# A tanh recurrence rewritten as one equation of second order: no state of speed, no products with the identity

## Chip, cores and metric

The kernel runs on one core of a Trainium2 chip. The metric is the device time of one execution in microseconds (us), lower is better.

## What is computed

A decoder of twelve sublayers on x of shape (4, 512, 256); after each sublayer the sum with x is layer-normalised. Everything is float32. The change lies inside the first sublayer, a causal self attention that is followed by a small recurrence and a feed-forward part. Cut to what matters:

```
attn = attention(layernorm(x)) @ out_w + out_b
x    = x + attn
xs   = layernorm(x); vs = 0
repeat 8 times:                      # DT = 0.1
    u  = tanh(attn @ w_ctx + xs @ w_x + b_inl)
    vs = vs + DT * (u - xs - vs)
    xs = xs + DT * vs
x = x + xs
x = x + gelu(layernorm(x) @ ff_w1 + ff_b1) @ ff_w2 + ff_b2
```

The first two terms inside the tanh do not change from step to step: `attn @ w_ctx + b_inl` is computed once and is called the drive. Only `xs @ w_x` is multiplied anew in each of the 8 steps.

## The kernel before

The program is a row of stages with a barrier of all engines between any two. A stage is written as one list of instructions per engine, in the order in which that engine executes them, and semaphores connect the lists. No scheduler moves anything: the order on each engine is that of the Python code, and an engine that waits at one instruction holds everything behind it.

The stage in question is `recurrence_stage` (L1590 to L1660). It is called once, from `l0_attn` (L1572). Its data stand turned, features on the partitions: for each batch b, a tile of 128 partitions x 2 blocks of features x 512 tokens, that is 128x1024 float32. A **turn** is one step s for one batch b; there are 8 x 4 = 32 turns, in the order of s, then b. Batch b has banks 2b and 2b+1 of PSUM, so the four batches fill all eight.

In each turn there is this work:

- TensorE multiplies the state by `w_x`: 4 products of 128x128 by 128x512 (L1614). In float32 each product is executed as two passes of 512 columns, so a turn has 8 records of MATMUL in the trace.
- The drive is added. For batches 0 and 2 (`under(b)`) TensorE does it, with 2 products of the drive with the identity (4 passes, L1608) in the same accumulation; for batches 1 and 3 VectorE adds it (`add_drive`, L1628).
- ScalarE takes the tanh: out of PSUM for batches 0 and 2 (L1656), in place in SBUF for 1 and 3 (L1660).
- VectorE does `speed` (L1635 in the first step, L1638 after it), `state` (L1640) and, except in the last step, `rest` (L1644), the part of the next speed that needs no tanh.

`add_drive(i + 1)` stands ahead of the updates of turn i in VectorE's list, so that ScalarE has its input early. The next stage (`out_norm_stage`, called with `turn_back`) transposes the final state back and adds it out of PSUM to `total` (L1581, 16 instructions of 128x256), then normalises.

## Time and profile before

| what | value |
|---|---|
| median of 3 runs | 6522.18 us (6514.44 to 6531.85) |
| the profiled execution, its own time | 6520.27 us |
| span of its instructions | 6518.5 us |
| the recurrence stage in it | 429.07 to 572.70 us |
| first instruction of the next stage | 573.18 us |
| instructions in the span | 87980 |

How to read the profile: PE is TensorE's matmul, PEld its load of weights, DVE VectorE, ACT ScalarE, POOL GpSimd. A busy share over the whole span is an average over stages with different limits, so the stretches of the one stage are what counts here. Matmuls are pipelined: the duration of one MATMUL record is longer than the distance from its start to the next start, and it is the distance that tells the rate. The same holds for VectorE, whose instruction can start a little before the record of the one ahead of it has ended.

### The profile page before, as it was taken

What the parts mean: (1) busy time and instruction counts of PE and PEld (TensorE: products, weight loads), DVE (VectorE), ACT (ScalarE), POOL (GpSimd) and SP (SyncE); (2) the same over time, 40 slices, a digit from 0 to 9 for tenths busy, and PEclk for the clock granted to TensorE, in tenths of its full rate; (3) what the DMA queues carried; (4) which work ended last, traced back from release to release, by engine and by line L of the source; (5) the groups of instructions that cost most, each with busy time, mean ns of one, the idle gap of its engine ahead of it and who ended that gap; (6) DMA issues with size and microseconds to landing.
All of it is one profiled execution on the core that took longest, in us unless ns stands there. A gap on an engine that the chain in (4) does not pass through costs nothing. (4 is left out here: it accounts for less than half of the span.)

```text
span 6518.5 us, 87980 instructions
## 1 busy us (share of the span) xinstructions
PE 4949.7 (76%) x28696; PEld 2644.0 (41%) x28751; DVE 4054.7 (62%) x13645; ACT 3212.1 (49%) x4800; POOL 2525.0 (39%) x1306
## 2 busy tenths in 40 slices
PE   3888899999568677667677666669855858888877
PEld 2444533333224344444444444446632532333325
DVE  3556344444535599999999999822352556666642
ACT  1532022222125499899899888812112413555551
POOL 1000155545310389889889877720111031000000
PEclk8999999999769688778777766679977978999988
DMA  5300100000043111101001100030015313231200
GB/s 114 42 1 0 34 11 3 9 1 1 5 78 41 59 31 32 34 24 35 27 24 28 30 14 14 9 88 1 1 24 89 46 39 70 41 61 31 41 11 27
DMA packets 174713, 206.76 MB, mean 32 GB/s; under 512 B 48804, under 2 KB 156076, under 8 KB 171436
## 3 DMA queue, kind: packets, MB, share of 16 engines
q1 hardware_dynamic: 150268, 160.56, 10.9%
q10 hardware_dynamic: 23984, 40.54, 4.2%
q8 instruction: 230, 3.77, 0.3%
q14 instruction: 231, 1.89, 0.1%
HBM read 144.68 MB, written 55.49 MB: 31 GB/s over the span
## 5 line engine op out<-in xcount | busy, mean ns | idle before, releaser
L1281 DVE MAX8 l_candidates<-psum 128x8 f32<-128x95 f32 (+1 forms) x4352 | 888.0, 248 | 132.1 <-PE psum L1095 131.3
L1108 PE MATMUL psum<-ident,l_probs 128*128 128x128 f32 (+1 forms) x3328 | 655.3, 354 | 369.6 <-ACT l_probsT L1198 342.2
L1011 POOL TENSOR_TENSOR l_below<-l_exps,l_signs 128x1601 f32<-128x1601 f32 x256 | 801.1, 3129 | 302.8 <-ACT l_signs L1214 296.7
L1018 POOL TENSOR_TENSOR l_probs<-l_exps,l_kept_signs 128x1601 f32<-128x1601 f32 x256 | 801.6, 3131 | 1.9 <-ACT l_kept_signs L1221 1.9
L1108 PEld LDWEIGHTS psum<-ident,l_probs 128*128 128x128 f32 (+1 forms) x3328 | 505.6, 183 | 556.4 <-ACT l_probsT L1198 442.9
L3910 ACT ACTIVATE l_ring<-psum 128x512 f32<-128x512 f32 (+1 forms) x832 | 468.1, 596 | 312.3 <-PE psum L3849 311.5
L3989 DVE TENSOR_REDUCE l_maxima<-psum 128x2 f32<-128x800 f32 (+1 forms) x512 | 481.3, 986 | 153.7 <-PE psum L3815 152.3
L1969 POOL TENSOR_TENSOR l_sums<-l_sums,l_ring 128x1024 f32<-128x1024 f32 x192 | 450.9, 2349 | 285.0 <-ACT l_ring L2087 283.4
L1095 PE MATMUL psum<-l_ks,l_qs 96*128 96x512 bf16 (+1 forms) x1024 | 318.9, 453 | 269.1 <-ACT l_exps L1241 268.1
L2087 ACT ACTIVATE l_ring<-psum 128x1024 f32<-128x1024 f32 (+1 forms) x208 | 213.0, 1024 | 611.5 <-PE psum L2049 611.5
L1241 ACT ACTIVATE l_exps<-psum,l_negmax 128x1601 f32<-128x1601 f32 x256 | 408.7, 1596 | 148.0 <-DVE l_negmax L1273 146.4
L1290 DVE MAX8 l_next_best<-l_below 128x8 f32<-128x1608 f32 x256 | 467.7, 1827 | 9.7 <-POOL l_below L1011 9.4
L1198 ACT ACTIVATE l_probsT<-psum 128x1024 f32<-128x1024 f32 (+1 forms) x512 | 434.9, 849 | 6.9 <-PE psum L1108 6.9
L1214 ACT ACTIVATE l_signs<-l_exps,l_edge_exp 128x1601 bf16<-128x1601 f32 x256 | 418.5, 1635 | 8.4
L1221 ACT ACTIVATE l_kept_signs<-l_exps,l_bound 128x1601 bf16<-128x1601 f32 x256 | 414.4, 1619 | 1.4 <-POOL l_probs L1018 1.4
L2628 ACT ACTIVATE l_ring<-psum 128x512 f32<-128x512 f32 (+1 forms) x480 | 260.9, 567 | 290.1 <-PE psum L2581 284.0
L2674 DVE TENSOR_REDUCE l_maxima<-psum 128x4 f32<-128x1024 f32 (+4 forms) x260 | 268.0, 1057 | 192.3 <-PE psum L2543 186.0
L2149 DVE TENSOR_REDUCE l_maxima<-psum 128x2 f32<-128x802 f32 (+1 forms) x256 | 244.7, 987 | 227.9 <-PE psum L2015 226.0
L3849 PE MATMUL psum<-l_qs,l_ks 99*128 99x512 bf16 (+1 forms) x832 | 314.8, 404 | 77.3 <-ACT l_ring L3910 33.5
L3815 PE MATMUL psum<-l_ks,l_qs 96*128 96x400 bf16 (+1 forms) x1024 | 283.7, 361 | 51.2 <-DVE l_recip L3993 22.5
L1310 DVE MATCH_REPLACE8 l_candidates<-l_first,l_candidates 128x34 f32<-128x34 f32 (+4 forms) x1536 | 320.6, 209 | 0.3
L1095 PEld LDWEIGHTS psum<-l_ks,l_qs 96*128 96x128 bf16 x1024 | 97.8, 116 | 459.1 <-ACT l_exps L1241 225.2
(603 smaller groups left out, 9190.3 us busy)
## 6 DMA issues: line engine op xcount, KB each, us to landing
l_ks<-l_k_parts SPq DMA_DIRECT2D x384, 50.0 KB, 2.0
l_ks<-l_k_parts SPq DMA_DIRECT2D x96, 200.1 KB, 7.0
l_k_parts<-l_parts SPq DMA_DIRECT2D x144, 128.0 KB
l_ks<-l_k_parts ACTq DMA_DIRECT2D x54, 256.0 KB, 8.6
l_q_parts<-l_parts SPq DMA_DIRECT2D x96, 128.0 KB
l_ctx_rows<-ctx_dram SPq DMA_DIRECT2D x8, 1536.0 KB
l_qs<-l_q_parts ACTq DMA_DIRECT2D x36, 256.0 KB, 16.0
l_v_kept<-l_v SPq DMA_DIRECT2D x4, 1872.0 KB, 6.5
```

Of the source, the lines that this page charges most:

```text
L1011: pool.tensor_tensor(best.below[:, 0:M], best.exps[:, n % EXPS], bufs.signs[:], ALU.mult).then_inc(below_ready, 1)
L1018: pool.tensor_tensor(best.probs[:, n % 2], best.exps[:, n % EXPS], bufs.kept_signs[:], ALU.mult).then_inc(probs_ready, 1)
L1095: last = t_.matmul(core.psum[:, chunk(c)], best.qs[0:ROWS, g % 2, q * P:(q + 1) * P], best.ks[0:ROWS, g % 2, chunk(c)], start=True, stop=True)
L1108: last = t_.transpose(core.psum[0:r, 4 * BANK + j * P:4 * BANK + (j + 1) * P], best.probs[:, n % 2, (kt + j) * P:(kt + j) * P + r], core.i ...
L1198: nc.scalar.activation(best.probsT[:, n % SLOTS, kt:kt + count], core.psum[:, 4 * BANK:4 * BANK + count * P].rearrange("p (k n) -> p k n", ...
L1214: nc.scalar.activation(bufs.signs[:], best.exps[:, n % EXPS], ACT.Sign, scale=-1.0 - 2.0 ** -20, bias=bufs.edge_exp[:, n % 2:n % 2 + 1], a ...
L1221: nc.scalar.activation(bufs.kept_signs[:], best.exps[:, n % EXPS], ACT.Sign, bias=bufs.bound[:, n % 2:n % 2 + 1], accum_out=best.wrong[:, ...
L1281: vec.max(bufs.candidates[:, n % 2, i * BEST:(i + 1) * BEST], core.psum[:, c:c + w]).then_inc(segment_step, 1)
L1290: vec.max(bufs.next_best[:], best.below[:]).then_inc(below_taken, 1)
L1969: pool.tensor_tensor(sums[0:r, g % 2], sums[0:r, g % 2], ring[0:r, e % RING], ALU.add).then_inc(summed, 1)
L3910: nc.scalar.activation(ring[0:r, e % RING], core.bank(4 + e % 2)[0:r], ACT.Exp, scale=SCALE).then_inc(exp_ready, 1)
L3989: last = vec.reduce_max(maxima[:, g % 2, q, h, half], bank[:, :, 0:widths[half]], AX.X)
```

## The change

The recurrence is written in the state alone. With r = sqrt(1 - DT), the kernel no longer keeps xs but xs divided by r to the power of the step, which gives one equation of second order:

```
held[s+1] = (of_state * held[s] - held[s-1]) + c[s] * u[s]
of_state  = (2 - DT - DT*DT) / r,     c[s] = DT*DT / r**(s+1)
```

Two tiles, `state` and `other`, hold the last two states in turn, and the new one overwrites the older in place; `speed` and `rest` are gone. Per turn VectorE now does three instructions: `add_drive` for every batch, now with a factor r**s on the product (L1626), `carry` (the bracket above, L1635, in the first step one TENSOR_SCALAR, L1632), and the update with the tanh (L1645). TensorE does only the products with `w_x` (L1613). ScalarE always reads SBUF (L1653). The 16 additions of the next stage carry the factor r**8 that undoes the scaling.

```diff
-                if under(b):
-                    if s:
-
-                        pe.wait_ge(tanh_ready, i - B + 1)
-                    for f in range(DT):
-                        nc.tensor.matmul(pair(b)[:, f], core.ident[:], drive[:, b, f], start=True, stop=False)
...
-                v.tensor_tensor(u[:, b], pair(b), drive[:, b], ALU.add).then_inc(driven, 1)
-
+                    dve.wait_ge(state_ready, i - B + 1)
+                v.scalar_tensor_tensor(out=u[:, b], in0=pair(b), scalar=root ** s, in1=drive[:, b], op0=ALU.mult, op1=ALU.add).then_inc(driven, 1)
+
+            def carry(i):
+
+                s, b = turns[i]
+                if s == 0:
+                    v.tensor_scalar(held(1)[:, b], held(0)[:, b], of_state - root, None, ALU.mult).then_inc(carried, 1)
+                else:
+                    dve.wait_ge(state_ready, i - B + 1)
+                    v.scalar_tensor_tensor(out=held(s + 1)[:, b], in0=held(s)[:, b], scalar=of_state, in1=held(s + 1)[:, b],
+                                           op0=ALU.mult, op1=ALU.subtract).then_inc(carried, 1)
+
+            add_drive(0)
             for i, (s, b) in enumerate(turns):
-                if i + 1 < len(turns) and not under(turns[i + 1][1]):
+                carry(i)
+                if i + 1 < len(turns):
                     add_drive(i + 1)
                 dve.wait_ge(tanh_ready, i + 1)
-                if s == 0:
-                    v.tensor_tensor(speed[:, b], u[:, b], state[:, b], ALU.subtract).then_inc(speed_ready, 1)
-                else:
-                    dve.wait_ge(rest_ready, i - B + 1)
-                    v.tensor_tensor(speed[:, b], u[:, b], rest[:, b], ALU.add).then_inc(speed_ready, 1)
-                dve.wait_ge(speed_ready, i + 1)
-                v.scalar_tensor_tensor(out=state[:, b], in0=speed[:, b], scalar=step_size * step_size, in1=state[:, b],
+                dve.wait_ge(carried, i + 1)
+                v.scalar_tensor_tensor(out=held(s + 1)[:, b], in0=u[:, b], scalar=step_size * step_size / root ** (s + 1), in1=held(s + 1)[:, b],
                                        op0=ALU.mult, op1=ALU.add).then_inc(state_ready, 1)
-                if s < steps - 1:
-                    dve.wait_ge(state_ready, i + 1)
-                    v.scalar_tensor_tensor(out=rest[:, b], in0=speed[:, b], scalar=1.0 - step_size, in1=state[:, b],
-                                           op0=ALU.mult, op1=ALU.subtract).then_inc(rest_ready, 1)
...
-                           evacuate=lambda bank, n: nc.vector.tensor_tensor(total[:, n], bank, total[:, n], ALU.add),
+                           evacuate=lambda bank, n: nc.vector.scalar_tensor_tensor(out=total[:, n], in0=bank, scalar=factor, in1=total[:, n], op0=ALU.mult, op1=ALU.add),
```

How the lists move. First VectorE, where the first step goes over into the second; before, the rows from the last addition of the drive in step 0 (batch 3) on. `xT_all` is the tile that holds u, and the brackets name what each instruction waits for:

```order
L1628 TENSOR_TENSOR l_0_xT_all<-psum,l_0_drive 128x1024 [waits products_ready_0]
L1635 TENSOR_TENSOR l_0_speed<-l_0_xT_all,l_0_state 128x1024 [waits tanh_ready_0]
L1640 SCALAR_TENSOR_TENSOR l_0_state<-l_0_speed,l_0_state 128x1024 [waits speed_ready_0]
L1644 SCALAR_TENSOR_TENSOR l_0_rest<-l_0_speed,l_0_state 128x1024 [waits state_ready_0]
L1635 TENSOR_TENSOR l_0_speed<-l_0_xT_all,l_0_state 128x1024 [waits tanh_ready_0]
L1640 SCALAR_TENSOR_TENSOR l_0_state<-l_0_speed,l_0_state 128x1024 [waits speed_ready_0]
L1644 SCALAR_TENSOR_TENSOR l_0_rest<-l_0_speed,l_0_state 128x1024 [waits state_ready_0]
L1628 TENSOR_TENSOR l_0_xT_all<-psum,l_0_drive 128x1024 [waits speed_ready_0,products_ready_0]
L1638 TENSOR_TENSOR l_0_speed<-l_0_xT_all,l_0_rest 128x1024 [waits rest_ready_0,tanh_ready_0]
```

VectorE at the same place after the change, from the addition of the drive of the last turn of step 0 on:

```order
L1626 SCALAR_TENSOR_TENSOR l_0_xT_all<-psum,l_0_drive 128x1024 [waits products_ready_0]
L1645 SCALAR_TENSOR_TENSOR l_0_other<-l_0_xT_all,l_0_other 128x1024 [waits carried_0,tanh_ready_0]
L1632 TENSOR_SCALAR l_0_other<-l_0_state 128x1024
L1626 SCALAR_TENSOR_TENSOR l_0_xT_all<-psum,l_0_drive 128x1024 [waits state_ready_0,products_ready_0]
L1645 SCALAR_TENSOR_TENSOR l_0_other<-l_0_xT_all,l_0_other 128x1024 [waits carried_0,tanh_ready_0]
L1635 SCALAR_TENSOR_TENSOR l_0_state<-l_0_other,l_0_state 128x1024 [waits state_ready_0]
L1626 SCALAR_TENSOR_TENSOR l_0_xT_all<-psum,l_0_drive 128x1024 [waits state_ready_0,products_ready_0]
L1645 SCALAR_TENSOR_TENSOR l_0_state<-l_0_xT_all,l_0_state 128x1024 [waits carried_0,tanh_ready_0]
```

Seven instructions for two turns have become six. Where L1640 and L1644 each waited for the instruction right in front of them, no instruction does so now: `carried` and `state_ready` were raised two or more instructions earlier.

TensorE from the start of the stage, before:

```order
L1600 UNCONDITIONAL_BRANCH [waits barrier_Pool_Activation_PE_DVE_SP_release]
L1608 MATMUL psum<-l_0_drive,ident 128x512 x2
L1614 MATMUL psum<-l_0_state,l_0_w_x 128x512 x8
L1608 MATMUL psum<-l_0_drive,ident 128x512 x2
L1614 MATMUL psum<-l_0_state,l_0_w_x 128x512 x8
L1608 MATMUL psum<-l_0_drive,ident 128x512 [waits tanh_ready_0]
L1608 MATMUL psum<-l_0_drive,ident 128x512
L1614 MATMUL psum<-l_0_state,l_0_w_x 128x512 [waits state_ready_0]
```

TensorE from the start of the stage, after:

```order
L1605 UNCONDITIONAL_BRANCH [waits barrier_Pool_Activation_PE_DVE_SP_release]
L1613 MATMUL psum<-l_0_state,l_0_w_x 128x512 x16
L1613 MATMUL psum<-l_0_other,l_0_w_x 128x512 [waits state_ready_0]
L1613 MATMUL psum<-l_0_other,l_0_w_x 128x512 x3
L1613 MATMUL psum<-l_0_other,l_0_w_x 128x512 [waits state_ready_0]
```

A row of this listing is a product, which the trace shows as two passes. Of 160 products in the stage the 32 with the identity are gone, and so is the wait for the tanh in front of them.

## Rows read from the trace of the kernel before

**Rows 1.** The profile's page: busy us, share and instructions of each engine.

```profile
PE 4949.7 (76%) x28696; PEld 2644.0 (41%) x28751; DVE 4054.7 (62%) x13645; ACT 3212.1 (49%) x4800; POOL 2525.0 (39%) x1306
```

**Rows 2.** Stretches of the recurrence stage and the gap behind it.

```profile
core 0: us, PE busy (x) PEld busy (x) DVE busy (x) ACT busy (x) POOL busy (x), PEclk, DMA share, GB/s
437.90:566.70 128.80, 128.74 (x300) 56.64 (x299) 123.44 (x104) 31.21 (x30) 0.00 (x0) 1.00 0.00 0
566.70:573.20 6.50, 0.00 (x0) 0.01 (x1) 5.92 (x5) 1.07 (x2) 0.00 (x0) 0.78 0.00 0
```

**Rows 3.** Groups of instructions in the stage: count, busy, mean ns, idle before.

```profile
L1614 PE MATMUL psum<-l_state,l_w_x 128*128 128x512 f32 x256 | 112.5, 592 | 0.0
L1640 DVE SCALAR_TENSOR_TENSOR l_state<-l_speed,l_state 128x1024 f32<-128x1024 f32 x32 | 39.2, 1225 | 1.1
L1644 DVE SCALAR_TENSOR_TENSOR l_rest<-l_speed,l_state 128x1024 f32<-128x1024 f32 x28 | 34.3, 1225 | 1.0
L1638 DVE TENSOR_TENSOR l_speed<-l_xT_all,l_rest 128x1024 f32<-128x1024 f32 x28 | 34.1, 1217 | 0.0
L1608 PE MATMUL psum<-l_drive,ident 128*128 128x512 f32 x64 | 30.1, 593 | 1.2 <-PEq L47 1.2
L1628 DVE TENSOR_TENSOR l_xT_all<-psum,l_drive 128x1024 f32<-128x1024 f32 x16 | 19.6, 1225 | 12.6 <-PE psum L1614 11.9
```

**Rows 4.** TensorE in order of time: starts of two pairs of turns.

```profile
437.73 1.88 PE L1608 MATMUL psum<-l_drive,ident 128*128 128x512 f32 x4
446.31 1.88 PE L1608 MATMUL psum<-l_drive,ident 128*128 128x512 f32 x4
```

**Rows 5.** VectorE in order of time, two turns and the start of the next.

```profile
489.43 1.23 DVE L1628 TENSOR_TENSOR l_xT_all<-psum,l_drive 128x1024 f32<-128x1024 f32 x1
490.57 1.22 DVE L1638 TENSOR_TENSOR l_speed<-l_xT_all,l_rest 128x1024 f32<-128x1024 f32 x1
491.82 1.23 DVE L1640 SCALAR_TENSOR_TENSOR l_state<-l_speed,l_state 128x1024 f32<-128x1024 f32 x1
493.08 1.23 DVE L1644 SCALAR_TENSOR_TENSOR l_rest<-l_speed,l_state 128x1024 f32<-128x1024 f32 x1
494.23 1.22 DVE L1638 TENSOR_TENSOR l_speed<-l_xT_all,l_rest 128x1024 f32<-128x1024 f32 x1
...
496.74 1.22 DVE L1644 SCALAR_TENSOR_TENSOR l_rest<-l_speed,l_state 128x1024 f32<-128x1024 f32 x1
498.02 1.23 DVE L1628 TENSOR_TENSOR l_xT_all<-psum,l_drive 128x1024 f32<-128x1024 f32 x1
```

**Rows 6.** The end of the stage in order of time, all engines.

```profile
566.68 1.23 DVE L1628 TENSOR_TENSOR l_xT_all<-psum,l_drive 128x1024 f32<-128x1024 f32 x1 [2.57 <-PE psum L1614]
567.94 1.06 ACT L1660 ACTIVATE l_xT_all<-l_xT_all 128x1024 f32<-128x1024 f32 x1 [3.67 <-DVE l_xT_all L1628]
...
571.47 1.23 DVE L1640 SCALAR_TENSOR_TENSOR l_state<-l_speed,l_state 128x1024 f32<-128x1024 f32 x1
573.18 1.28 ACT L1804 ACT_TABLE_LOAD   x1 [4.18 <-PEq L47]
```

**Rows 7.** Reads of PSUM with two tensor operands outside the stage.

```profile
L2319 DVE SCALAR_TENSOR_TENSOR l_rest<-psum,l_bq,l_parts 128x512 f32<-128x512 f32 x5 | 3.8, 750 | 35.5 <-ACT l_parts L2303 35.5
L1581 DVE TENSOR_TENSOR l_total<-psum,l_total 128x256 f32<-128x256 f32 x16 | 6.4, 402 | 1.4 <-POOL l_x_ff L1825 1.4
```

**Rows 8.** Two stretches ahead: length, PE busy (records), clock, DMA share, GB/s.

```profile
300.00:360.00 60.00, 52.24 (x457) 0.97 0.01 2
400.00:429.00 29.00, 20.20 (x64) 0.77 0.00 1
```

**Rows 9.** The 128x128 transposes at either clock: merged row, and stretches.

```profile
363.42 3.69 PE L281 MATMUL psum<-ident,l_o 128*128 128x128 f32 x32 [1.66 <-PEq L47]
361.00:369.00 8.00, 5.05 (x38) 4.38 (x39) 3.45 (x6) 2.39 (x4) 0.00 (x0) 1.00 0.00 1
597.00:601.00 4.00, 3.86 (x18) 3.89 (x19) 0.98 (x2) 1.55 (x2) 0.00 (x0) 0.50 0.01 4
```

More of the change, by code:

```diff
@@ L1562, in l0_attn @@
         with ExitStack() as steps:
-            drive, state, speed, rest = (steps.enter_context(nc.sbuf_tensor(core.named(n), [P, B, DT, S], F32)) for n in ("drive", "state", "speed", "rest"))
-            attnT = speed
+            drive, state, other = (steps.enter_context(nc.sbuf_tensor(core.named(n), [P, B, DT, S], F32)) for n in ("drive", "state", "other"))
+            attnT = other
             product_stage(core, [job for b in range(B) for job in columns_out(core, wo, xT[:, b], attnT[:, b], S, bias=bo_col)])
@@ L1570, in l0_attn @@
                 *[job for b in range(B) for job in columns_out(core, w_ctx, attnT[:, b], drive[:, b], S, bias=gains["b_inl"])]])
-            recurrence_stage(core, w_x, drive, state, speed, rest, xT, STEP, STEPS)
+            factor = recurrence_stage(core, w_x, drive, state, other, xT, STEP, STEPS)
             def turn_back(bank, n):
@@ L1613, in _ @@
                     for k in range(DT):
-                        last = nc.tensor.matmul(pair(b)[:, f], w_x[:, k, f * P:(f + 1) * P], state[:, b, k],
-                                                start=(k == 0 and not under(b)), stop=(k == DT - 1))
+                        last = nc.tensor.matmul(pair(b)[:, f], w_x[:, k, f * P:(f + 1) * P], held(s)[:, b, k], start=(k == 0), stop=(k == DT - 1))
                 last.then_inc(products_ready, 1)
@@ L1650, in _ @@
             for i, (s, b) in enumerate(turns):
[L1651 to L1660 removed]
+                act.wait_ge(driven, i + 1)
+                nc.scalar.activation(u[:, b], u[:, b], ACT.Tanh).then_inc(tanh_ready, 1)
+    return root ** steps
 def quad_plan(quads, kts):
```

20 lines of the change are left out of this document (7 added, 13 removed).

## The prediction

> **What bounds the kernel now.** I begin with the page's busy shares, only to see that they say nothing here: TensorE 76% and VectorE 62% are averages over twelve sublayers [rows 1]. The stage has to be read by itself. In the stretch from 437.90 to 566.70 TensorE is busy for 128.74 of 128.80 us at a granted clock of 1.00, its higher level of 2.4 GHz; VectorE is busy for 123.44; ScalarE for 31.21; the DMA share is 0.00 [rows 2]. So two engines are nearly full at once, and no transfer runs below the stage that could be uncovered or collided with.
>
> Which of the two sets the pace is told by distances. In the groups of the stage no pass of TensorE had any idle time in front of it except the first, and there are 256 passes with `w_x` and 64 with the identity [rows 3]. Two turns, 16 passes with `w_x` and 4 with the identity, take 446.31 - 437.73 = 8.58 us, or 0.429 us a pass [rows 4]. 320 such passes are 137.3 us, which from the start of the stage at 429.07 ends at 566.4; the last `add_drive` starts 0.27 behind that, at 566.68. TensorE never waited in these 32 turns.
>
> VectorE's list of the same two turns has 7 instructions. An instruction that waits for the one right in front of it starts 1.25 to 1.26 us after it (490.57 to 491.82, 491.82 to 493.08). One that does not starts 1.14 to 1.15 after it (489.43 to 490.57, 493.08 to 494.23). The distance in front of `add_drive` is 1.28, 496.74 to 498.02 [rows 5]. I read that 1.28 as the wait for TensorE, because the sum of the seven is TensorE's 8.58 exactly; with 1.14 there it would be 8.45. TensorE is the bound, VectorE lies 0.13 us per two turns behind it. The tail is VectorE's: from the last `add_drive` at 566.68 to the end of the last update at 572.70 it is 6.02 us [rows 6].
>
> **The change part by part.**
>
> TensorE loses 64 passes of 0.429: 27.5 us. What remains is 8 passes per turn, 3.43 us. The wait for the tanh in front of the identity products goes too, which was no wait in the trace (0.0 to 1.2 us in all [rows 3]).
>
> VectorE goes from 108 instructions in the stage (32 + 28 + 28 + 16 + 4; the four are the first step's `speed`) to 96. All are tensor instructions on 128x1024, and the forms of before cost the same: 1225 ns for SCALAR_TENSOR_TENSOR with two SBUF operands, 1217 for TENSOR_TENSOR, 1225 out of PSUM [rows 3]. The new form, SCALAR_TENSOR_TENSOR out of PSUM, is not in the stage. It is elsewhere at 128x512, 750 ns with two operands, against 402 ns for a TENSOR_TENSOR at 128x256 [rows 7]: 348 ns for 256 more elements, so 1024 elements come to 750 + 2 x 348 = 1446 from these two if the slope held, and 1225 by the stage's own PSUM row. I take 1225, because at 128x1024 both the other PSUM form and the other SCALAR_TENSOR_TENSOR cost just that, and keep 1446 as a bound: 0.22 us more per turn; below 1225 no row of this size lies but the 1217. The four TENSOR_SCALAR of the first step lie in front of an `add_drive` that waits for TensorE anyway; they can cost nothing below 2.2 us each.
>
> The decisive quantity is the distance, not the duration. After the change none of the three instructions of a turn waits for the one in front of it, so I take 1.14 for all three: 3.43 us per turn [rows 5]. That is equal to TensorE's 3.43 within what the rows resolve. Both engines are full, and neither gives way by more than some hundredths of a microsecond per turn.
>
> Is the loop closed in time? From `add_drive(i)` the order on VectorE is update of i-1, `carry(i)`, `add_drive(i+1)`, update of i: 4 x 1.14 = 4.57 us until the update starts, 5.8 until it ends. The tanh, 1.06 us and started 1.26 behind `add_drive` [rows 6], is done at 2.3. The products of the same batch one step later must start 4 turns - 3.43 - 0.27 = 10.0 us behind `add_drive(i)`. That leaves 4.2 us, so TensorE finds its state ready.
>
> The stage then: first `add_drive` at 429.07 + 3.43 + 0.27 = 432.77; the last at 566.68 - 27.46 = 539.22. Behind it come update 30, `carry(31)` and update 31, which starts at 539.22 + 3 x 1.14 = 542.64 and ends 1.23 later at 543.87. Before it was 572.70, so the stage is 28.8 us shorter: 27.5 from the passes, 1.4 from a tail of 4.65 instead of 6.02 us.
>
> The next stage starts 0.48 us behind the end as before. Its 16 additions become SCALAR_TENSOR_TENSOR, which I price like TENSOR_TENSOR (402 ns [rows 7]), since the two forms differ by 8 ns in the stage; at +0.05 each it would be 0.8 us. All else is unchanged.
>
> Sum against the profiled execution's own time: 6520.27 - 28.8 = 6491.5. That execution lies 1.9 us below the median of the runs shown, so for a median I say 6493.
>
> **A rule against the change.** The two SCALAR_TENSOR_TENSOR with two float32 operands in SBUF, `carry` and the update, have a form that was there before as L1644 and L1640, at 1225 ns, 8 ns over the TENSOR_TENSOR of the same size [rows 3]. The Trainium skill, "Vector Engine (DVE) Microarchitecture Reference", section "Points that are easy to get wrong", says that this form with two sources in SBUF that are not bf16 runs at half throughput. The trace does not agree. Its result is a rival below.
>
> **The rivals.**
>
> *VectorE paces the stage (17%).* For it: the two engines are level, and the 1.28 in front of `add_drive` may be the price of an instruction with two waits that reads PSUM, not TensorE's. If only that distance is 1.28, a turn is 3.57: 32 of them from 432.77 end at 547.0, a gain of 25.7, 6494.6 on the profiled time. If all three are 1.25, it ends at 553.0, gain 19.7, 6500.6; with 1446 ns out of PSUM and 1.14 twice 3.74 a turn, nearly the same; with 1.28 thrice 6503.2. Against: L1638 has two waits as well and starts 1.14 after its neighbour.
>
> *The clock falls, and it ends slower (3%).* If VectorE paces at 3.75, TensorE pauses for 0.3 us in each turn and is busy for 92%. Ahead of the stage a stretch with 52.24 of 60 us busy was granted 0.97, one with 20.20 of 29 us 0.77 [rows 8]. The transposes took 3.69 / 32 = 0.115 us each at clock 1.00 and 3.86 / 18 = 0.214 at 0.50 (1.2 GHz), a factor of 1.86 [rows 9]. A turn at that level would be 6.38 instead of 3.43, 2.95 more: all 32 turns +94, which is 6586. It decides from 10 turns on, where the gain is eaten; 17 slow turns make it measurably slower. Against: 92% is above the 87% that kept 0.97. The Trainium skill, "TensorE: Matmul & The Clock Gate", section "A second HAM failure mode: psum-queue depth-cycling", tells of a kernel that lost and regained its clock through short idles while it cycled through the banks of PSUM; no row here shows it.
>
> *Half throughput of the two SBUF forms (1%).* A turn of 1.14 + 4 x 1.14 = 5.70 ends the stage at 615.2, 42 us later: 6563. The rows of the same form at 1225 speak against it.
>
> *The rest of the program gives it back (9%).* The three runs shown spread over 17.4 us without any change. Where later stretches are granted another clock after the shift, the gain could be lost in part; nothing in the profile says in which direction. It gives 6501 to 6520.
>
> **How the numbers follow.** My forecast, TensorE as the bound at 3.43 a turn, has 70%; its own range is 6493 plus or minus half the spread of the runs shown, 6484 to 6502. The measurement of this kernel can tell about 0.3%, 19.6 us, from no change. Of my forecast's cases nearly all are beyond that (0.68), of VectorE's pace two thirds (0.11): faster 0.79. Within 0.3% is the rest of those and most of the last rival: 0.16. Slower is the clock, the half throughput and a remainder: 0.05. The range leaves out the two slow rivals and the outer half of the last one, and takes in 1.28 thrice (6503 plus noise) at the top and the lowest shown run less 28.8 and some 9 below it: 6477 to 6509.
>
> **What would show it right or wrong.** In the changed profile L1613 has 256 passes at 0.429 and no idle in front of them, and clock 1.00 through the stage; L1626 starts every 3.43 us; L1645 and L1635 start 1.14 behind their neighbours; the last L1645 ends near 543.9. If the distances on VectorE are 1.25, or TensorE shows idle time in front of L1613 released by L1645, VectorE has become the bound. Wrong altogether would be a granted clock below 1.00, an L1626 well above 1225 ns, or a stage that is 29 us shorter in a program that is not.

## The result, and the profile after

The changed kernel takes 6510.70 us (median of 22 runs, 6478.10 to 6527.97), the kernel before took 6528.42 (22 runs, 6511.60 to 6544.07). The ratio is 0.9972, with a 95% interval of 0.9962 to 0.9982: faster by 17.7 us. The forecast was 6493 us, from 28.8 us saved, with a range of 6477 to 6509. The result lies above the range. The gain is 0.28%, just below the 0.3% that the prediction took as the least that can be told from no change; with 22 runs of each the interval leaves out 1.

The profiled execution of the changed kernel has a span of 6501.0 us and an own time of 6502.65, that of before 6518.5 and 6520.27. I begin where the change is. The page's first part answers to [rows 1]:

```profile
PE 4942.3 (76%) x28632; PEld 2642.8 (41%) x28687; DVE 4034.2 (62%) x13633; ACT 3213.7 (49%) x4800; POOL 2525.6 (39%) x1306
```

TensorE has 64 instructions fewer and VectorE 12, as counted. But TensorE's busy time fell by only 7.4 us, where 64 passes of 0.429 us are 27.5. A busy time that doesn't fall with its instructions is the first hint that something else became slower.

The stretches of the stage (the first from its first pass to the last `add_drive`, the second behind it) answer to [rows 2]:

```profile
core 0: us, PE busy (x) PEld busy (x) DVE busy (x) ACT busy (x) POOL busy (x), PEclk, DMA share, GB/s
428.40:538.50 110.10, 110.10 (x256) 48.52 (x256) 103.36 (x92) 34.07 (x32) 0.00 (x0) 1.00 0.00 0
538.50:543.40 4.90, 0.00 (x1) 0.00 (x0) 4.76 (x5) 1.06 (x1) 0.00 (x0) 0.90 0.00 0
```

TensorE is busy in all of the 110.10 us, at a granted clock of 1.00 (2.4 GHz). The groups of the stage answer to [rows 3]; the last row is the next stage's and answers to the second of [rows 7]:

```profile
L1613 PE MATMUL psum<-l_state,l_w_x 128*128 128x512 f32 x128 | 55.7, 593 | 1.2 <-PEq L47 1.2
L1613 PE MATMUL psum<-l_other,l_w_x 128*128 128x512 f32 x128 | 55.6, 592 | 0.0
L1626 DVE SCALAR_TENSOR_TENSOR l_xT_all<-psum,l_drive 128x1024 f32<-128x1024 f32 x32 | 39.2, 1225 | 7.2 <-PE psum L1613 7.2
L1635 DVE SCALAR_TENSOR_TENSOR l_state<-l_other,l_state 128x1024 f32<-128x1024 f32 x16 | 19.5, 1220 | 0.0
L1645 DVE SCALAR_TENSOR_TENSOR l_state<-l_xT_all,l_state 128x1024 f32<-128x1024 f32 x16 | 19.5, 1216 | 0.1
L1632 DVE TENSOR_SCALAR l_other<-l_state 128x1024 f32<-128x1024 f32 x4 | 2.7, 686 | 0.0
...
L1581 DVE SCALAR_TENSOR_TENSOR l_total<-psum,l_total 128x256 f32<-128x256 f32 x16 | 6.4, 403 | 1.3 <-POOL l_x_ff L1819 1.3
```

The 256 passes have no idle time in front of them but the first, so TensorE still sets the pace. The new form out of PSUM takes 1225 ns at L1626, and 403 ns at L1581 against 402 before.

TensorE in order of time, the starts of two groups of 32 passes (four turns), answers to [rows 4]:

```profile
442.21 13.90 PE L1613 MATMUL psum<-l_other,l_w_x 128*128 128x512 f32 x32
455.94 13.90 PE L1613 MATMUL psum<-l_state,l_w_x 128*128 128x512 f32 x32
```

455.94 - 442.21 = 13.73 us for four turns, 3.43 a turn and 0.429 a pass. VectorE in the same manner, one turn and the start of the next, answers to [rows 5]:

```profile
489.31 1.22 DVE L1635 SCALAR_TENSOR_TENSOR l_other<-l_state,l_other 128x1024 f32<-128x1024 f32 x1
490.47 1.23 DVE L1626 SCALAR_TENSOR_TENSOR l_xT_all<-psum,l_drive 128x1024 f32<-128x1024 f32 x1
491.62 1.22 DVE L1645 SCALAR_TENSOR_TENSOR l_other<-l_xT_all,l_other 128x1024 f32<-128x1024 f32 x1
492.75 1.22 DVE L1635 SCALAR_TENSOR_TENSOR l_other<-l_state,l_other 128x1024 f32<-128x1024 f32 x1
493.91 1.23 DVE L1626 SCALAR_TENSOR_TENSOR l_xT_all<-psum,l_drive 128x1024 f32<-128x1024 f32 x1
```

The distances are 1.16, 1.15, 1.13 and 1.16, and from one `add_drive` to the next it is 3.44. The end of the stage answers to [rows 6]:

```profile
538.54 1.23 DVE L1626 SCALAR_TENSOR_TENSOR l_xT_all<-psum,l_drive 128x1024 f32<-128x1024 f32 x1
539.68 1.22 DVE L1645 SCALAR_TENSOR_TENSOR l_state<-l_xT_all,l_state 128x1024 f32<-128x1024 f32 x1
540.81 1.22 DVE L1635 SCALAR_TENSOR_TENSOR l_state<-l_other,l_state 128x1024 f32<-128x1024 f32 x1
542.14 1.23 DVE L1645 SCALAR_TENSOR_TENSOR l_state<-l_xT_all,l_state 128x1024 f32<-128x1024 f32 x1
543.90 1.51 PE L1577 MATMUL psum<-ident,l_state 128*128 128x128 f32 x6 [5.39 <-PEq L47]
```

The stage runs from 428.40 to 543.37, 114.97 us, where before it was 143.63: 28.66 shorter, against 28.8 forecast. The other profiles agree: from ScalarE's first instruction of the stage to its first of the next it is 115.50 us in all eight profiles in which the new stage has no added VectorE work and keeps its products, and 144.14 or 144.15 in five with before's stage. The stage began 0.67 us earlier than before. So at the start of the next stage the changed kernel is 29.3 us ahead. At the end of the span it is 17.5 ahead. **The stage gave what was forecast, and in these two profiles the rest of the program took 11.8 us of it back**, in code that the change touches only in the 16 additions shown above. From the start of the next stage to the end of the span, before and after, a fence for each kernel:

```profile
573.18:6518.50 5945.32, 4527.65 (x26537) 2429.50 (x26574) 3720.18 (x13144) 3030.35 (x4493) 2492.51 (x1259) 0.84 0.15 30
```

```profile
543.86:6501.00 5957.14, 4547.58 (x26537) 2440.31 (x26574) 3720.97 (x13144) 3031.36 (x4493) 2493.06 (x1259) 0.83 0.14 30
```

All counts are equal, VectorE's, ScalarE's and GpSimd's busy times grow by about 1 us or less, and TensorE's by 19.9 us at a lower mean clock. The 11.8 us are a balance of gains and losses. The cross attention of the second layer starts 1580.7 us behind the start of the next stage before and 1575.1 after, so up to there the changed kernel wins another 5.6 us. In the cross attention it loses 10.0, and behind it 7.4 more. These are the stretches of the cross attention before and after:

```profile
2153.90:4221.30 2067.40, 1425.52 (x11566) 914.44 (x11566) 1882.61 (x10112) 1824.37 (x2544) 1703.15 (x679) 0.75 0.10 28
```

```profile
2119.00:4196.40 2077.40, 1438.56 (x11566) 922.07 (x11566) 1883.73 (x10112) 1824.45 (x2544) 1703.45 (x678) 0.74 0.10 28
```

The stage does the same work: the counts agree on TensorE, VectorE and ScalarE, the busy times of VectorE and ScalarE to 1.2 us. Only TensorE's differs, by 13.0 us, and the stage is 10.0 longer. A stretch inside it, nearly the same work in both, loses 5.6 us:

```profile
2507.30:2659.90 152.60, 110.75 (x907) 69.99 (x905) 143.97 (x781) 142.35 (x204) 136.31 (x57) 0.82 0.13 34
```

```profile
2471.90:2630.10 158.20, 118.27 (x911) 75.09 (x915) 144.09 (x780) 142.65 (x205) 135.89 (x57) 0.75 0.13 33
```

Here TensorE was granted 0.82 before and 0.75 after, a mean of stretches at its two levels. TensorE is busy for 1425.52 of 2067.40 us of this stage in before, its clock falls and comes back, and where it is at the lower level differs from profile to profile. The question is what decides that: something in the change, or nothing that it controls.

### The profile page after: what moved, and what is told of

It reads as the page before. It is cut to its first block and busy times, and to the rows that moved or that the text cites. A ratio compares the mean times of both kernels' runs of the same rounds, so it can differ in the third digit from the quotient of the medians.

```text
span 6501.0 us, 87843 instructions
## 1 busy us (share of the span) xinstructions
PE 4942.3 (76%) x28632; PEld 2642.8 (41%) x28687; DVE 4034.2 (62%) x13633; ACT 3213.7 (49%) x4800; POOL 2525.6 (39%) x1306
## 5 line engine op out<-in xcount | busy, mean ns | idle before, releaser
L2081 ACT ACTIVATE l_ring<-psum 128x1024 f32<-128x1024 f32 (+1 forms) x208 | 213.1, 1024 | 611.4 <-PE psum L2043 611.4
L1307 DVE MAX8 l_first<-l_candidates 128x8 f32<-128x34 f32 (+4 forms) x1280 | 281.5, 220 | 9.0
```

## Experiments

The kernels were measured in sessions: in one session some kernels and the kernel before run on the same chip. e1 to e4 share a session, and so do e5 to e8, e9 to e12, e13 to e16, and e17 with e18, each on another chip. "Saved" below is the mean of the kernel before in the same session less the mean of the kernel, in us, plus what was added on purpose; with a standard error. The "rest" is the time from the start of the next stage to the end of the span, in a profile.

**Is the gain of the stage there in timed runs, without the later sublayers? (e17, e18)** Both kernels leave out all but the first sublayer.

```
-    decoder(nc, args, out)
+    decoder(nc, args, out, layers=range(1))
```

> The kernel before cut behind its first sublayer (the other eleven are left out, the output is the state after the first). It ends at about 733 us with the last output transferred. It serves as the measure for the next one: what the recurrence gains with nothing of the later part behind it, in executions without the profiler.

> The changed kernel cut the same way. If the recurrence really gains 28.7 us in every execution and only the later eleven sublayers spread it: 28 to 30 us less than the cut kernel before, with a scatter of 1 to 3 us. If part of the loss is in the stage itself whenever no profiler is attached: 18 us less.

735.18 us (732.36 to 740.39) and 708.86 (704.88 to 712.03), 5 runs each: 27.2 +- 2.0 saved by the means. The gain of the stage is real, and 18 is too little for it. No full changed kernel was timed on that chip; that the rest is lost behind the first sublayer is read from this and from the profiles together.

**Half of the change: the drive added by VectorE alone, with the old recurrence (e7)**

```
-    under = lambda b: b % 2 == 0
+    under = lambda b: False
...
+            add_drive(0)
             for i, (s, b) in enumerate(turns):
```

> Half of the change: the old recurrence with speed, state and rest, but no products with the identity, the drive is added by VectorE in all 32 turns. By the distances read before (1.14, 1.14, 1.25, 1.26) a turn is 4.8 us on VectorE, the stage 157 us instead of 143.6, 13 us slower; TensorE is busy for 3.43 of 4.8, 72%, and the question is whether its clock stays at 1.00. If VectorE were not the one that is full, the stage would be 115 us.

From the first pass of the stage to the first of the next it takes 154.9 us where before took 144.2: 10.6 longer. VectorE has four instructions a turn now, and the turn is theirs. The profile of e7 in order of time:

```profile
535.11 3.70 PE L1614 MATMUL psum<-l_state,l_w_x 128*128 128x512 f32 x8 [1.08 <-DVE l_state L1641]
536.23 1.22 DVE L1628 TENSOR_TENSOR l_xT_all<-psum,l_drive 128x1024 f32<-128x1024 f32 x1
537.36 1.22 DVE L1639 TENSOR_TENSOR l_speed<-l_xT_all,l_rest 128x1024 f32<-128x1024 f32 x1
538.61 1.23 DVE L1641 SCALAR_TENSOR_TENSOR l_state<-l_speed,l_state 128x1024 f32<-128x1024 f32 x1
539.87 1.23 DVE L1645 SCALAR_TENSOR_TENSOR l_rest<-l_speed,l_state 128x1024 f32<-128x1024 f32 x1
```

The distances are 1.13, 1.25 and 1.26, and TensorE waits 1.08 us in each turn of 4.78 for L1641. The stretch from the first product of the stage to the end of its last, and one that reaches into the next stage:

```profile
428.60:572.30 143.70, 116.73 (x256) 46.41 (x256) 135.87 (x116) 32.99 (x31) 0.00 (x0) 1.00 0.00 0
428.00:586.00 158.00, 119.45 (x269) 49.19 (x270) 148.18 (x131) 36.66 (x35) 2.69 (x4) 0.97 0.00 0
```

With a pause in every turn from the second step on and TensorE busy in 116.73 of 143.70 us the granted clock is 1.00 as long as the products run; the 0.97 of the longer stretch comes from the 11 us without a product behind them. This is the case that the prediction's clock rival feared, with longer pauses, and the clock did not fall. The page "TensorE: Matmul & The Clock Gate" of the Trainium skill, section "A second HAM failure mode: psum-queue depth-cycling", describes a kernel in which TensorE idles briefly between groups of matmuls while it cycles through the banks of PSUM, and whose clock goes up and down; this stage also goes through the banks in turn, and here the clock stayed at 1.00.

The whole run took 6689.89 us (one run), 168 more, for another reason. The change of rounding reached a branch on data in the second layer's cross attention, which picks the largest probabilities and repairs a row when the quick selection isn't sure. In e7 that repair ran:

```profile
L1427 DVE MAX8 l_first<-l_probs 128x8 f32<-128x1601 f32 x7 | 12.8, 1829 | 0.2
L1431 DVE MATCH_REPLACE8 l_probs<-l_first,l_probs 128x1601 f32<-128x1601 f32 x7 | 12.7, 1813 | 0.0
```

These groups have no instructions in before or after. The rest is 6104.9 us against 5945.3. Of these 159.6 us more, 147 lie in one place: from the instruction that writes the flags of doubtful rows (L1483) to the next stage's first product it takes 150.5 us in e7 and 3.0 in before. The prediction had no such rival: a change in the last bits can cost more in this kernel than the whole gain.

**The other half: the new recurrence with the identity products kept (e8).** Batches 0 and 2 get their drive from TensorE as before, and their tanh reads PSUM. The factor on the product is left out for these two batches, so their values are not the reference's.

```
+    under = lambda b: b % 2 == 0
...
+                if under(b):
+                    if s:
+                        pe.wait_ge(tanh_ready, i - B + 1)
+                    for f in range(DT):
+                        nc.tensor.matmul(pair(b)[:, f], core.ident[:], drive[:, b, f], start=True, stop=False)
...
-            add_drive(0)
...
-                if i + 1 < len(turns):
+                if i + 1 < len(turns) and not under(turns[i + 1][1]):
...
```

> The other half: the second-order recurrence, but the products with the identity stay for batches 0 and 2 (for these the factor on the product is left out, so the values are not the reference's). VectorE has 2.5 instructions per turn, 2.9 us, TensorE 4.29 us as before. If TensorE bounds the stage, it is 141 to 143 us long as before, and no gain comes from the shorter list of VectorE; if VectorE bounded it, it would be 110 to 120 us.

143.0 us to the next stage instead of 144.2: 1.2 shorter. VectorE is freed, and nobody needs it:

```profile
429.50:571.50 142.00, 139.31 (x325) 61.22 (x323) 89.07 (x79) 34.37 (x34) 0.00 (x0) 1.00 0.00 0
```

So one half alone costs 10.6 us in the stage, the other alone gives 1.2, and both together 28.7. Neither engine's list could be shortened alone with more profit than 1.2 us. The whole of e8 took 6540.86 us (one run), 19.4 more than the mean of before beside it, although its stage is shorter: its rest is 5963.8 us, the longest of all but e7's. Its values differ from the reference's, so this alone says nothing on the change.

**The same two kernels again, on another chip (e1, e2)**

> The changed kernel once more, for its profile alone. Between the stage before and after the change 28.7 us are gained in the recurrence, and 11 of them are given back later, in stretches whose granted clock differs (the longest, the second layer's cross attention from 2165 us on, took 10.1 us longer at a mean clock of 0.736 instead of 0.745). Theory A (the clock by place: the later stretches get their clock by when they run, and the shift sets that): this profile shows the same granted clocks in the same stretches as the first profile of the changed kernel, within 0.002, and the later part takes the same time within 2 us. Theory C (chance): the later part and its clocks differ from the first profile by as much as the first profile differs from the kernel before, 5 to 15 us.

> The kernel before once more, for its profile alone. Theory A: the same clocks in the same stretches as in its first profile (0.745 in the long cross attention), later part the same within 2 us. Theory C: they scatter by 5 to 15 us, and the two kernels overlap.

One run each: 6510.30 (span 6508.6) and 6522.74 (span 6521.1). From the start of the next stage to the end of the span e1 takes 5960.2 us and e2 5944.7, against 5957.1 and 5945.3 in the first two profiles. The loss came back in a second pair of profiles, and looked like a property of the change.

**The time given back to the clock: a pad behind the recurrence (e3: 28.7 us, e4: 1.4 us).** If the later clock depends on when the later stages start, the pad of e3 restores before's course. Both edits also add a sixth semaphore to the stage.

```
             dve.wait_ge(state_ready, len(turns))
...
+            step(v.tensor_tensor(spare[:, 0:4096], of[:, 0:4096], of[:, 0:4096], ALU.add))     # e3: six of these
+            step(v.tensor_tensor(spare[:, 0:1672], of[:, 0:1672], of[:, 0:1672], ALU.add))     # e3: then one of these
+            step(v.tensor_tensor(spare[:, 0:1135], of[:, 0:1135], of[:, 0:1135], ALU.add))     # e4: this one alone
```

> The changed kernel with seven additions on VectorE behind the last update of the recurrence, one waiting for the other, which only take time: 28.7 us, so that the next stage starts where it starts before the change. Theory A (clock by place): the later part gets back the clocks of the kernel before, and the whole takes the time of before, 6528 (ratio 1.000). Theory B (the changed code itself makes the later part slower, by fewer instructions in front of it and other addresses): the later part keeps the 11 us, and the whole takes 6539 (ratio 1.0017). Theory C (chance): ratio between, and the profile's later part is like neither.

> The changed kernel with one addition on VectorE of 1.37 us behind the last update. Theory A (clock by place): a shift by this little moves every later stretch against the moments at which its clock is set, so the later part changes by several us in either direction; if the 11 us come from the place alone, this one can be faster than the changed kernel although it does more: 6500 to 6511. Theory B: 1.4 us longer than the changed kernel, 6512, ratio 0.9974. Theory C: the same, within the scatter.

e3's profile is what the theory wants: the pad lies where it should, and the rest takes 5944.9, before's; e4's takes 5958.6. The times say something else. e3: 1.0015 (1.0005 to 1.0025, 11 runs), so less the pad it saves 18.9 +- 2.8, as little as without it. e4: 0.9966 (0.9953 to 0.9978, 6 runs), less its pad 21.8 +- 3.2. Moving the later stages back doesn't bring back the missing 10 us. A profile had spoken for a theory that eleven timed runs refuse.

**The places of instructions on an engine.** The change shortens each engine's list, and what follows moves to other places in it. e5 gives TensorE's places back to the changed kernel, with 32 tiny products at the end of its loop; e6 moves before's by as much; e9 puts 14 semaphore instructions at the end of ScalarE's list, e10 puts 6 at the end of VectorE's in before.

```
+            pe.wait_ge(driven, len(turns) - B + 1)                   # e5; in e6 tanh_ready
+            for _ in range(32):
+                nc.tensor.matmul(core.psum[0:1, 0:1], core.ident[:, 0:1], core.ident[:, 0:1], start=True, stop=True)
...
+            for _ in range(14):                                      # e9
+                nc.scalar.sem_inc(driven, 1)
...
+            for _ in range(6):                                       # e10
+                nc.vector.sem_inc(driven, 1)
```

> The changed kernel with 32 products of one column by one column behind TensorE's last product of the recurrence, in the 4.7 us in which TensorE is idle there: 64 loads and 64 passes, so that every later instruction of TensorE stands at the same place of its instruction stream as in the kernel before. So far the padded kernel (same places as the changed one, same start of the next stage as before) took 6530 against 6520 of before, as if the changed code itself cost 10 us in the later part. Theory B (places in TensorE's stream): the 10 us come back, and the ratio is 0.9956, or 6491.5. Theory A and C (it is when things run, or chance): the stage ends at the same time as in the changed kernel, so the ratio stays at 0.997.

> The converse: the kernel before with the same 32 small products in TensorE's idle 6 us behind its last product, which moves every later instruction of TensorE by 128 places, as many as the change does (in the other direction). Nothing else changes, no engine that ends the stage is touched. Theory B: the later part gets slower by about 10 us, ratio 1.0015. Theories A and C: ratio 1.000.

> The changed kernel with 14 increments of a semaphore that nobody waits for any more, at the end of ScalarE's list of the stage. The change took 14 instructions out of that list (waits), and this puts every later instruction of ScalarE back to its place in the instruction stream. They lie in ScalarE's idle time. So far: restoring TensorE's places alone did not bring the later part back (0.998), moving them alone in the kernel before did no harm (0.9999). Theory B1 (ScalarE's places): ratio 0.9956 to 0.996. If it is something else: 0.997 to 0.998 as the changed kernel.

> The kernel before with 6 increments of an unneeded semaphore behind VectorE's last instruction of the recurrence: VectorE's later instructions move by 6 places, as the change moves them (6 more, counting the waits), and the stage gets 0.1 us longer. Theory B2 (VectorE's places): the later part gets 5 to 10 us slower, ratio 1.001 to 1.0015. If it is something else: 1.000.

The tiny products are hidden behind VectorE's tail in e5, so they cost nothing of their own:

```profile
544.86 1.74 PE L1617 MATMUL psum<-ident 128*1 128x1 f32 x64
550.32 1.94 PE L1577 MATMUL psum<-ident,l_state 128*128 128x128 f32 x8 [3.72 <-PEq L47]
```

e5: 0.9980 (0.9970 to 0.9991, 12 runs), saved 13.9 +- 2.6, no better; e6: 0.9999 (0.9990 to 1.0008, 12 runs), no worse. The loss of 10 us that theory B wanted in e6 isn't there (saved 1.0 +- 2.1), so TensorE's places are not it. e9: 0.9966 (0.9955 to 0.9977, 12 runs), saved 22.3 +- 3.6; its runs lie in two groups, 6480 to 6491 and 6504 to 6513, which no one cause per kernel explains. The mean granted clock of each run goes with them: 0.845 to 0.846 in the five of the first group, 0.840 to 0.844 in the seven of the second. e10: 1.0009 (0.9999 to 1.0020, 11 runs), saved -5.4 +- 3.7, unclear, though its profile's rest is 5960.3, longer than the changed kernel's 5957.1. The rests of e5, e6 and e9 are 5956.6, 5941.5 and 5960.5.

**Other values, same work (e11).** One constant of the old recurrence differs in its last bits.

```
-                    v.scalar_tensor_tensor(out=rest[:, b], in0=speed[:, b], scalar=1.0 - step_size, in1=state[:, b],
+                    v.scalar_tensor_tensor(out=rest[:, b], in0=speed[:, b], scalar=(1.0 - step_size) * (1.0 + 2.0 ** -21), in1=state[:, b],
```

> The kernel before with one constant of the recurrence changed in its last bits (1 - step times 1 + 2^-21), no instruction added, removed or moved. The change rounds differently from the kernel before, and so does this. Theory D (the values: something later takes its time from them): the later part differs from before, by some us, or by 160 if a repair branch is taken as in the run with the drive on VectorE. If values do not matter: ratio 1.000 and the same profile in every stretch.

1.0001 (0.9992 to 1.0010, 11 runs), saved -2.2 +- 2.5. These other bits alone don't cost the time, as long as they don't reach the repair.

**One semaphore more at the stage's barrier (e12, and the same kernel again as e14; e15 in before; e16 with e9's edit).** The change has one semaphore fewer to clear. An unused one gives that back:

```
-    with stage(nc, "products_ready", "driven", "tanh_ready", "carried", "state_ready") as (
+    with stage(nc, "products_ready", "driven", "tanh_ready", "carried", "state_ready", "unused") as (
...
```

> The changed kernel with a sixth, unused semaphore in the recurrence stage, so that SyncE clears six behind it as before. In the profiles taken so far the four kernels in which SyncE clears one less have a second layer cross attention of 2077.0 to 2077.6 us, the others 2066.5 to 2074.1. Theory B3 (SyncE's places or the numbers of the semaphores): that stretch comes back to 2074 or less in the profile, and the ratio to 0.9956 to 0.9968. If it is something else: 2077 and 0.997 to 0.998.

> The changed kernel once more, timed beside the three below on the same chip. If the 11 us are lost wherever the changed code runs: ratio 0.9972, as found in 22 runs on another chip. If the chip decides: anything from 0.9956 to 0.999.

> The changed kernel with the unused sixth semaphore, again, because six runs were too few (0.9966, 0.9953 to 0.9979) and its one profile had a later part 18 us shorter than the changed kernel's. Theory E (the later part falls into one of several courses of its granted clock, and which one is settled by where instructions lie, not by what the recurrence does): the same later part again in the profile, 5936 within 5 us, and a ratio of 0.9956 to 0.9965, that is the whole 28.7 us or nearly. Chance: the later part is anywhere between 5936 and 5958, and the ratio is 0.997 to 0.998.

> The kernel before with an unused seventh semaphore, so that SyncE clears one more behind the stage. No work is changed. Theory E: the later part may move by up to 15 us in its profile in either direction, and the ratio by up to 0.002; it must not follow the recurrence. If only the changed recurrence disturbs the later part: 1.000, and the later part 5942.

> The changed kernel with both the unused semaphore and the 14 increments at the end of ScalarE's list, so that SyncE's and ScalarE's later instructions stand at their places of before. If these two places are what matters: ratio 0.9956. Theory E says no more than that it lies between 0.995 and 0.998.

e12's profile looked like the answer: a rest of 5939.3 us, and the cross attention shorter than before's. e14 is the same kernel, instruction for instruction, with a rest of 5956.6. The stretches of that stage, e12 and then e14:

```profile
2126.20:4186.80 2060.60, 1423.01 (x11566) 915.05 (x11566) 1883.25 (x10112) 1824.07 (x2545) 1702.73 (x678) 0.74 0.10 28
```

```profile
2126.30:4206.10 2079.80, 1430.03 (x11566) 917.93 (x11566) 1882.82 (x10112) 1823.76 (x2545) 1703.23 (x679) 0.74 0.10 28
```

They start 0.1 us apart, do the same work, and differ by 19.2 us, nearly twice what is to be explained. They part early. The 34 us that begin 30 us behind the stage's start, e12 and then e14:

```profile
2156.20:2190.20 34.00, 26.39 (x66) 10.36 (x65) 6.28 (x41) 8.72 (x18) 1.00 (x4) 0.73 0.28 94
```

```profile
2156.30:2190.30 34.00, 31.83 (x55) 12.94 (x54) 0.00 (x0) 5.31 (x14) 0.56 (x2) 0.51 0.14 37
```

TensorE was granted 0.73 in the one and 0.51 in the other, and got 66 and 55 instructions done. Up to there both do the same work with the same pauses. The one difference is that eight transposes at 2135.8 took 1.87 us in e12 and 1.49 in e14, whose clock rose a little earlier, so that e14 is 0.3 us ahead. The same two pairs of products, without idle time in front of them, e12 and then e14:

```profile
2157.23 0.70 PE L266 MATMUL psum<-l_down_v,l_exps 128*128 128x256 f32 x2
2157.86 0.69 PE L266 MATMUL psum<-l_bv,ones 1*128 1x256 f32 x2
```

```profile
2156.93 0.98 PE L266 MATMUL psum<-l_down_v,l_exps 128*128 128x256 f32 x2
2157.84 1.22 PE L266 MATMUL psum<-l_bv,ones 1*128 1x256 f32 x2
```

So the clock fell first, in the middle of unbroken work, and no transfer or wait that e12 didn't have brought it down; e12 kept the higher level until about 2165. VectorE's next instruction comes at 2181.72 in e12 and 2192.14 in e14: 10.4 of the 19.2 us are lost here. ScalarE's evictions in these stretches show the two levels, e12 and then e14, in order of time:

```profile
2174.52 0.37 ACT L1188 COPY l_v<-psum 128x256 f32<-128x256 f32 x1 [0.88 <-PE psum L266]
2175.77 0.37 ACT L1188 COPY l_v<-psum 128x256 f32<-128x256 f32 x1 [0.88 <-PE psum L266]
```

```profile
2181.93 0.37 ACT L1188 COPY l_v<-psum 128x256 f32<-128x256 f32 x1 [1.93 <-PE psum L266]
2184.23 0.37 ACT L1188 COPY l_v<-psum 128x256 f32<-128x256 f32 x1 [1.93 <-PE psum L266]
```

The same copy comes every 1.25 us while TensorE is at its higher level, and every 2.30 us while it is at its lower. A run of such copies at the lower level is how the microseconds go. But this place doesn't explain the first pair of profiles. The same 34 us in before and in the changed kernel:

```profile
2183.90:2217.90 34.00, 31.89 (x55) 12.93 (x54) 0.00 (x0) 5.26 (x14) 0.73 (x3) 0.51 0.15 37
```

```profile
2149.00:2183.00 34.00, 31.74 (x55) 12.93 (x54) 0.00 (x0) 5.41 (x14) 0.69 (x3) 0.52 0.15 37
```

Both had the early fall. Of the 18 profiles that hold this stage 17 were granted 0.51 or 0.52 in this stretch, and e12 alone 0.73. Before and after part at other places.

The timed runs of all, by session:

| kernel | runs | ratio, 95% interval | saved, us |
|---|---|---|---|
| changed kernel, first session | 22 | 0.9972 (0.9962 to 0.9982) | 18.1 +- 2.9 |
| e3, e4 (less their pads) | 11, 6 | 1.0015 (1.0005 to 1.0025), 0.9966 (0.9953 to 0.9978) | 18.9 +- 2.8, 21.8 +- 3.2 |
| e5 | 12 | 0.9980 (0.9970 to 0.9991) | 13.9 +- 2.6 |
| e6 (before, TensorE moved) | 12 | 0.9999 (0.9990 to 1.0008) | 1.0 +- 2.1 |
| e9, e12 | 12, 6 | 0.9966 (0.9955 to 0.9977), 0.9966 (0.9953 to 0.9979) | 22.3 +- 3.6, 25.2 +- 4.2 |
| e10, e11 (before, edited) | 11, 11 | 1.0009 (0.9999 to 1.0020), 1.0001 (0.9992 to 1.0010) | -5.4 +- 3.7, -2.2 +- 2.5 |
| e13 (changed kernel), e14, e16 | 6, 6, 6 | 0.9948 (0.9932 to 0.9964), 0.9946 (0.9929 to 0.9962), 0.9947 (0.9933 to 0.9961) | 33.0 +- 5.1, 33.8 +- 5.6, 33.5 +- 4.1 |
| e15 (before and a semaphore) | 12 | 0.9991 (0.9981 to 1.0002) | 4.2 +- 3.0 |

e13, e14 and e16 agree, so neither the semaphore nor ScalarE's places do anything that six runs each can tell. Yet the changed kernel itself saved 18.1 in the first session and 33.0 in this one, a difference of 14.9 +- 5.9. Kernels with the new recurrence agree within a session, as far as their errors tell, and differ between sessions.

The mean granted clock, which every timed run has on record, points the same way. Of the 22 runs of the changed kernel the fastest, 6478.10 us, had 0.848 and the slowest, 6527.97, had 0.839. In the session of e13, where nothing was lost, the means are 0.8442 for before and 0.8438 for the changed kernel; in that of e5 they are 0.8444 for before and 0.8421 for e5, in that of e9 0.8460 and 0.8431. The shorter stage alone, 28.7 us less at 1.00, lowers the mean by 0.0007 (an estimate from before's 0.846 over 6518.5 us). In most sets of runs of before, time and clock go together less closely.

**What these runs settle, and what not.** Settled: the stage is 28.7 us shorter, and no wait, transfer or added work in it or at its barrier eats the gain. TensorE's places (e6) and other last bits (e11) cost nothing in before; giving back the time at which the later stages start (e3) doesn't give back the 10 us; the semaphore and ScalarE's places change nothing beside the changed kernel (e13, e14, e16). Settled too is that a stage of 2.07 ms takes 2060.6 or 2079.8 us in the same kernel, and that 10.4 of these 19.2 us follow from an earlier fall of TensorE's granted clock, in the middle of the same work.

What remains is a reading: the later part falls into one of several courses of that clock, which differ by 10 to 15 us. It rests on e12 against e14, on e10, e11 and e15 (rests of 5960.3, 5955.2 and 5954.1 in kernels that have before's work, against 5941 to 5945 of before, e2 and e6), and on the first session against e13's. The profiles as a whole support it: nine profiles of kernels with the new recurrence (all but e3, with its long pad, and e8) have a mean rest of 5954.6 us (5939.3 to 5960.5), six with before's work 5950.2 (5941.5 to 5960.3), a difference of 4.4 +- 3.7. So the 11.8 us of the first pair of profiles are no property of the change that can be told from scatter.

Open: what decides the course; whether the change has a share in it, since four of the five sessions saved less than 28.7; whether the chip or the hour makes the sessions differ; and so whether 18 or 33 us is the better figure. Except in e13's session no set of timed runs of the changed kernel itself stood beside the edited ones, so e3, e4, e5, e9 and e12 can be compared with it only across sessions, which differ by as much as is to be explained. VectorE's places were tried in before only, with an unclear result.

## Why the prediction missed

**The bound, and which engine keeps it: right.** TensorE has 256 passes of 0.429 us with no idle time between them. The 1.28 us in front of `add_drive` was TensorE's wait, as I had read it: in the changed kernel the same distance is 1.16, and it is another instruction with two waits that reads PSUM. VectorE is level, not ahead, and the two don't get into each other's way. The rival in which VectorE paces (17%) didn't come. Its prices were some 1.2 us too low: 32 turns were added to the start of the first `add_drive`, where the stage ends 31 turns and the tail behind it.

**The price of the unseen form: right at the end that I took.** 1225 ns out of PSUM, and not 1446. The four TENSOR_SCALAR take 686 ns and are hidden.

**Distances of 1.14: right.** They are 1.13 to 1.16. The Trainium skill, "Vector Engine (DVE) Microarchitecture Reference", section "Measured stream behaviour on trn2", gives 1.0417 ns per column and about 75 ns per instruction where the queue overlaps them, measured on streams of integers. An estimate from that page is 1142 ns for 1024 columns. By its figures the trace agrees, with 1.13 to 1.16 us, for instructions that don't wait for the one in front.

**Half throughput (1%): refuted by L1635 and L1645**, at 1220 and 1216 ns with two float32 sources in SBUF each.

**The tail: 0.18 us off.** It took 4.83 us and not 4.65, since update 31 waits for `carry(31)` right in front of it and starts 1.33 behind it, not 1.14. I had counted three distances without asking which pair depends on each other. In the last turn no `add_drive` lies between `carry` and the update, so here an instruction does wait for the one right in front of it, other than the section on the change says.

**The clock rival (3%): didn't come**, and e7 shows that its premise doesn't hold here: with TensorE busy for 116.73 of 143.70 us, 81%, the clock stayed at 1.00.

**"All else is unchanged": this is the step that failed.** It stood in the sum as zero and measured 11.8 us in the profile, and 28.7 - 17.7 = 11.0 in the timed medians of the first session. In e13's session the same term comes out at 28.7 - 33.0 = -4.3 +- 5.1, so it is no fixed cost: it is a term with a spread of some 15 us that the sum had without one. I had named it as a rival at 9%, with 6501 to 6520, and that is the case that came. Its mechanism, later stretches that are granted another clock, is what the rows show; what sets that clock stays open. It had too small a chance because I asked for a reason why the shift should cost, instead of reading the spread of 17.4 us in the three runs shown as the size of what these stretches can do. The range let half of this case go, and the result lies in that half by 1.7 us.

**The base: the second term that was off.** 6.2 of the 17.7 us between forecast and result aren't the change at all: three runs had a median of 6522.18, 22 runs have 6528.42. Either error alone would have stayed inside the range: the measured gain of 17.7 us from the base of three runs is 6504.5. The forecast by the ratio was 0.9956, measured 0.9972.

## What to carry to other kernels

When two engines are level, count both lists: half of this change cost 10.6 us and the other half gave 1.2, and only together did they give 28.7. Where later stages go back and forth between the two levels of the granted clock, a gain made ahead of them can arrive with an error of their own, here some 10 to 15 us; give that a chance of its own in the forecast, by the spread of the runs, and judge it by many timed runs of both kernels side by side, on more than one chip, never by one profile. And look for branches on data behind a change of rounding: here such a branch cost about 150 us.

## What the runs showed of the hardware

- A VectorE instruction of 128x1024 float32 starts 1.13 to 1.16 us after its neighbour when it doesn't depend on it, and 1.25 to 1.33 after it when it does. Ordering a list so that neighbours are independent was worth about 0.1 us per pair.
- SCALAR_TENSOR_TENSOR costs what TENSOR_TENSOR costs, out of PSUM too (1225 ns at 128x1024, 403 against 402 at 128x256); a float32 TENSOR_SCALAR of 128x1024 out of SBUF costs 686.
- Pauses of 1.08 us in each turn of 4.78 left the granted clock at 1.00 in e7 as long as its products ran, while the cross attention, with a mean of 0.74, took 2060.6 us in one execution and 2079.8 in another of the same instructions.
- In e14 the granted clock fell in the middle of products without idle time between them, in e12 the same products ran on at the higher level (1.22 against 0.69 us for the same pair); the pair of executions then differed by 10.4 us at VectorE's next instruction.
- The same pair of kernels saved 18.1 +- 2.9 us in one session and 33.0 +- 5.1 in another, on other chips.
